# A recurrent block, two attention layers and two MLPs on eight cores: stage one mixes ten steps ahead, first MLP rows are normed within attention, and weights and rows of the next stages are loaded earlier

### Which function is being tuned?

```python
# x: (8, 4096, 1024)
n = layernorm(x); p = shift(n)                       # p: the token before
r, k, v = sigmoid(mix_r(n, p) @ Wr.T), mix_k(n, p) @ Wk.T, mix_v(n, p) @ Wv.T
# scan over tokens, w = exp(-exp(decay)), eu = exp(first)
wkv = (num + eu * exp(k) * v) / (den + eu * exp(k) + 1e-9)
num, den = num * w + exp(k) * v, den * w + exp(k)
x = x + groupnorm(r * wkv) @ Wo.T                    # statistics per head over all tokens
y = layernorm(x)
for l in range(2):
    h = shift_half(y)                                # second half of the channels from the token before
    q, k, v = h @ wqkv[l];  q, k = rotary(l2norm(q)), rotary(l2norm(k))
    y = y + local_attention(q, k, v, window=512) @ wo[l]
    h = layernorm(shift_half(y)) * lg[l] + lb[l]
    a, g = h @ w1[l] + b1[l]
    y = y + (a * gelu(g)) @ w2[l] + b2[l]
out = x + y
```

### What does the change do?

- Stage one: the mix runs ten steps ahead of the scan (nine before), with its norm, transposes and loads a turn further; the wait for the mixed buffer to be free moves behind the subtraction. The tiles move to fixed addresses, and the stage's output goes to DRAM by chunk and partition. GpSimd loads W_o's weights in the last 16 steps.
- W_o stage: its loads two chunks ahead are issued at the start of a chunk, not after its second tile. Attention layer 0's first rows are loaded here; the wl weights of layer 0 are loaded in attention instead.
- Attention: when the last chunk's projections are done, SyncE loads the MLP's first rows and its vectors, and VectorE norms those rows in the second half of the last chunk; the MLP starts with the transposes. To have room, layer 1 has another place for wq and other tiles.

```diff
 # stage one
-        FIRST = -22
+        FIRST = -23
...
-                e.dma_start(out=d["sc_out"][128 * (s % 8):128 * (s % 8 + 1), TC * (s // 8):TC * (s // 8 + 1)],
+                e.dma_start(out=d["sc_out"][s // 8, :, s % 8, :],
...
+                if s >= NS - 2 * DT and s % 2 == 0:
+                    e.wait_ge(a_ap, NT)
+                    g = (s - NS) // 2 + DT
+                    e.dma_start(out=K.wob[:, g, :], in_=d["woT"][128 * g:128 * (g + 1), :]).then_inc(K.wob_ld, 16)
...
-                u = t + 17
+                u = t + 18
...
-                q = t + 9
+                q = t + 10
...
-                        if qc >= 2:
-                            e.wait_ge(p_r, 8 * (qc - 1))
                     e.tensor_sub(df[q % 2][:, :], h[:, qg, 1:TC + 1], h[:, qg, 0:TC]).then_inc(v_df, 1)
...
+                    if qg == 0 and qc >= 2:
+                        e.wait_ge(p_r, 8 * (qc - 1))
                     for m in "rkv":
 # W_o stage
-                e.dma_start(out=ob[c % 2][:, :, :],
-                            in_=d["sc_out"][:, t0:t0 + TC].rearrange("(g p) t -> p g t", p=128)).then_inc(h_ld[c % 2], 16)
+                e.dma_start(out=ob[c % 2][:, :, :], in_=d["sc_out"][c, :, :, :]).then_inc(h_ld[c % 2], 16)
...
+                if c + 2 < NCH:
+                    e.wait_ge(v_y, 8 * (c + 1))
+                    if c:
+                        e.wait_ge(a_ln, 4 * c)
+                    load(c + 2)
...
-                    if i == 1 and c + 2 < NCH:
-                        e.wait_ge(v_y, 8 * (c + 1))
-                        load(c + 2)
...
-            for g in range(DT):
-                e.dma_start(out=wob[:, g, :], in_=d["woT"][128 * g:128 * (g + 1), :]).then_inc(w_ld, 16)
...
-            for g in range(4):
-                e.dma_start(out=wl[:, g, :], in_=d["wol0"][128 * g:128 * (g + 1), :]).then_inc(K.wl_ld, 16)
+            e.memset(K.hb0[0:1, 0, 512:1024], 0.0).then_inc(g_set, 1)
+            e.wait_ge(d_f[0], 64)
+            first_rows(e, d["sc_xf0"], K.hb0, h_ld0)
 # attention
+                if c == NCH - 3:
+                    e.wait_ge(p_p, n0["p_p"] + 8 * NCH)
+                    e.wait_ge(p_w, n0["p_w"] + WORK["v", NCH - 1, 3] + 1)
+                    xs_ld, xu_ld = K.semD[3], K.semD[5]
+                    e.dma_start(out=K.xs0[l][1:128, 0, :], in_=d["sc_xm"][0:127, 512:1024]).then_inc(xs_ld, 16)
+                    e.dma_start(out=K.xs0[l][:, 1, :], in_=d["sc_xm"][127:255, 512:1024]).then_inc(xs_ld, 16)
+                    e.dma_start(out=K.xu0[l][:, :, :],
+                                in_=d["sc_xm"][0:TC2, :].rearrange("(i p) f -> p i f", p=128)).then_inc(xu_ld, 16)
+                    for t, n in ((K.lg, "lg%d"), (K.lb, "lb%d"), (K.b1a, "b1a%d"), (K.b1g, "b1g%d"), (K.b2[l], "b2l%d")):
+                        e.dma_start(out=t[:, :], in_=d[n % l]).then_inc(K.semD[2], 16)
...
+            if l == 1:
+                e.memset(hb[0][0:1, 0, 512:1024], 0.0).then_inc(g_set, 1)
+                first_rows(e, src, hb[0], h_ld0)
...
+                    if c == NCH - 1 and h >= 4:
+                        if h == 4:
+                            e.wait_ge(K.semD[9], 9 * l + 1)
+                            stat(0, 0)
+                            stat(0, 1)
+                            aggr(0)
+                        elif h == 7:
+                            apply(0, 0)
+                            apply(0, 1)
+                        for step in {4: (0, 1, 2), 5: (3, 4, 5, 6), 6: (7, 8)}.get(h, ()):
+                            rstd(0, step)
 # MLP
-            for t, n in ((lg, "lg%d"), (lb, "lb%d"), (b1a, "b1a%d"), (b1g, "b1g%d"), (b2, "b2l%d")):
-                e.dma_start(out=t[:, :], in_=d[n % l]).then_inc(s_ld, 16)
...
-            stat(0, 0)
-            stat(0, 1)
-            aggr(0)
-            for step in range(9):
-                rstd(0, step)
-            apply(0, 0)
-            apply(0, 1)
             spread(0, 0)
```

More of the change, by code:

```diff
@@ L124, in __init__ @@
         self.bias_sb = sb(nc, st, "bias_sb", [128, 8], F32)
-        self.wq = at_(nc, "wq", [128, 8, 1536], BF16, AT_WQ)
+        self.wq = [at_(nc, "wq%d" % l, [128, 8, 1536], BF16, AT_WQ[l]) for l in range(2)]
+        self.xu0, self.xs0, self.hn = [[at_(nc, n + "_%d" % l, [128, 2, m], dt, AT_WQ[l] + kb) for l in range(2)]
+                                       for n, m, dt, kb in (("xu0", 1024, F32, 0), ("xs0", 512, F32, 8), ("hn", 1024, BF16, 12))]
+        self.b2 = [at_(nc, "b2_%d" % l, [128, 1024], F32, AT_WQ[l] + 20) for l in range(2)]
+        self.bst = [at_(nc, "bst_%d" % i, [128, 2, 6], F32, AT_SMALL + 0.375 + i / 16) for i in range(2)]
+        self.mv = at_(nc, "mv", [128, 2, 2], F32, AT_SMALL + 0.5)
+        self.vh, self.xh, self.nb, self.rs = [at_(nc, n, [128, 2], F32, AT_SMALL + 0.53125 + k / 32)
+                                              for k, n in enumerate(("vh", "xh", "nb", "rs"))]
+        self.shf = at_(nc, "shf", [128, 2], I32, AT_SMALL + 0.65625)
+        self.lg, self.lb, self.b1a, self.b1g = [at_(nc, n, [128, m], F32, AT_SMALL + 0.6875 + kb)
+                                                for n, m, kb in (("lg", 8, 0), ("lb", 8, 0.03125), ("b1a", NJ, 0.0625), ("b1g", NJ, 0.15625))]
         self.wl = at_(nc, "wl", [128, 4, 1024], BF16, AT_WL)
@@ L156, in stage_rkv @@
         x_ld, d_out = (x_ld0, x_ld1, x_ld2, x_ld3), (d_out0, d_out1, d_out2)
[L157 to L174, removed]
+        x = [at_(nc, "x%d" % p, [128, 1024], F32, AT_WOB + 4 * p) for p in range(4)]
+        top = [AT_WOB + 16]
@@ new lines, in stage_rkv, with put @@
+        below = [3]
+        def put(name, shape, dtype):
+            kb = (int(np.prod(shape[1:])) * (2 if dtype == BF16 else 4) + 31) // 32 / 32
+            at = below if below[0] + kb <= AT_WOB else top
+            at[0] += kb
+            return at_(nc, name, shape, dtype, at[0] - kb)
+        w = {n: put(n, [128, 8, 1024], BF16) for n in ("wr", "wk", "wv")}
+        w_eu = put("w_eu", [128, 24], F32)
+        hn = [put("hn%d" % p, [128, 1024], F32) for p in range(2)]
+        hT = [put("hTA%d" % p, [128, 8, TC + 1], F32) for p in range(2)]
@@ new lines, in stage_rkv @@
+        bst = [put("bstA%d" % p, [128, 2, 6], F32) for p in range(2)]
+        mv = [put("mvA%d" % p, [128, 2], F32) for p in range(2)]
+        rs = [put("rsA%d" % p, [128, 3], F32) for p in range(2)]
+        df = [put("df%d" % p, [128, TC], F32) for p in range(2)]
+        Bx = {n: [put("B%s%d" % (n, p), [128, 8, TC], BF16) for p in range(2)] for n in "rkv"}
+        ek, eu, ekv = [[put("%s%d" % (n, p), [128, TC], F32) for p in range(2)] for n in ("ek", "eu", "ekv")]
+        er = [put("er%d" % p, [128, TC], F32) for p in range(3)]
@@ L175, in stage_rkv @@
+        nd = [put("nd%d" % p, [128, 2, TC + 1], F32) for p in range(3)]
+        car = put("car", [128, 8, 2, 1], F32)
+        outb = [put("outb%d" % p, [128, TC], BF16) for p in range(3)]
+        junk = put("junk", [128, TC], BF16)
+        asum, qsum = [put(n, [128, 8, NCH], F32) for n in ("asum", "qsum")]
+        fin8 = put("fin8", [128, 48], F32)
         ps_t = [ps_(nc, st, "psT%d" % i, [128, 4, 128]) for i in range(2)]
@@ L190, in sync_f @@
             for t in range(FIRST, NS + 1):
-                n = (t + 19) // 2 + 4
-                if t % 2 and 4 <= n < NT:
+                n = (t + 20) // 2 + 4
+                if t % 2 == 0 and 4 <= n < NT:
                     load(n)
@@ L196, in sync_f @@
                     e.wait_ge(a_cp, s + 1)
-                    e.dma_start(out=d["sc_out"][128 * (s % 8):128 * (s % 8 + 1), TC * (s // 8):TC * (s // 8 + 1)],
-                                in_=outb[s % 3][:, :]).then_inc(d_out[s % 3], 16)
+                    e.dma_start(out=d["sc_out"][s // 8, :, s % 8, :], in_=outb[s % 3][:, :]).then_inc(d_out[s % 3], 16)
             for p in range(3):
@@ L256, in scalar_f @@
                                  AF.Copy).then_inc(a_ev, 1)
-                n = (t + 20) // 2
-                if t % 2 == 0 and 0 <= n < NT:
+                n = (t + 21) // 2
+                if t % 2 and 0 <= n < NT:
                     e.wait_ge(v_ag, n + 1)
@@ L262, in scalar_f @@
                     e.activation(rs[n % 2][:, 0:1], rs[n % 2][:, 2:3], AF.Exp, scale=-0.5).then_inc(a_rs, 1)
-                n = (t + 19) // 2
-                if t % 2 and 0 <= n < NT:
+                n = (t + 20) // 2
+                if t % 2 == 0 and 0 <= n < NT:
                     e.wait_ge(v_nm, n + 1)
@@ L633, with mlp_norm, stat, aggr @@
                "p_av": 64, "v_rc": 64, "v_av": 64, "d_xm": 128}
+PER_LAYER_D = {"w_ld": 512, "w2_ld": 16 * NJ, "s_ld": 80, "xu_ld": 128, "g_set": 9, "v_bn": 64, "v_ag": 32,
+               "v_rs": 13 * NCH2, "v_hn": 64, "p_tp": 32, "v_tp": 128, "p_ag": NJ * NCH2, "a_g": NJ * NCH2,
+               "v_f": NJ * NCH2, "p_w2": NJ * NCH2, "g_x": 32, "v_ev": 64, "d_out": 256}
+def mlp_norm(e, K, l, xs, xu):
```

(72 more changed lines are left out.)

97 lines of the change are left out of this document (30 added, 67 removed).

### Where does the old version spend its time?

How to read it: one execution, slowest core, us unless ns; L and a number is a source line. 1 busy time by engine, 2 the same in 40 slices (tenths; PEclk the granted TensorE clock), 3 DMA queues, 4 the chain that set the end, 5 groups by cost and what they waited for, 6 DMA issues and landing times. The chain is left out here.

```text
span 3806.3 us, 68168 instructions; the slowest of 8 cores (3778.8 to 3806.3 us)
## 1 busy us (share of the span) xinstructions
PE 3248.3 (85%) x23080; PEld 2049.3 (54%) x23080; DVE 1994.3 (52%) x4535; ACT 1429.0 (38%) x2706; POOL 466.5 (12%) x456
## 2 busy tenths in 40 slices
PE   2776776476999949999999997899958999999999
PEld 1332332132444427777777774344426777777776
DVE  4999997374777623333333332677733333333332
ACT  2555554133778701111111111687832222222221
POOL 1222211101000101000000000000011110110111
PEclk9888888688999969999999998999978999999999
DMA  6111000784453652111111104355481121121120
GB/s 141 46 42 43 31 16 16 192 279 120 105 143 110 140 130 56 62 47 38 56 40 45 57 29 101 64 139 134 117 187 59 42 78 51 67 78 47 71 78 23
DMA packets 127588, 316.27 MB, mean 83 GB/s; under 512 B 17602, under 2 KB 50882, under 8 KB 127252
## 3 DMA queue, kind: packets, MB, share of 16 engines
q1 hardware_dynamic: 84564, 236.41, 18.0%
q0 software_dynamic: 42688, 75.50, 11.2%
HBM read 286.69 MB, written 92.27 MB: 100 GB/s over the span
## 5 line engine op out<-in xcount | busy, mean ns | idle before, releaser
L1149 PE MATMUL psM_ag_m<-hT_m,w 128*128 128x256 bf16 x10752 | 1277.7, 273 | 11.0 <-DVE hT_m L1227 10.6
L1149 PEld LDWEIGHTS psM_ag_m<-hT_m,w 128*128 128x128 bf16 x10752 | 1046.9, 98 | 262.9 <-issue 38.7
L1257 DVE SCALAR_TENSOR_TENSOR fsc_m<-psM_ag_m,b1a_m,glx_m 128x256 bf16<-128x256 f32 x704 | 340.4, 484 | 1167.3 <-ACT glx_m L1117 1159.3
L1117 ACT ACTIVATE glx_m<-psM_ag_m,b1g_m 128x256 f32<-128x256 f32 x704 | 335.2, 476 | 1474.4 <-PE psM_ag_m L1149 1434.1
L1164 PE MATMUL psM_acc_m<-w,fsc_m 128*128 128x512 bf16 (+1 forms) x2816 | 712.0, 379 | 0.0
L775 ACT ACTIVATE at<-psA_sim,bnd 128x512 bf16<-128x512 f32 (+1 forms) x608 | 373.5, 682 | 45.8 <-PE psA_sim L821 45.8
L1164 PEld LDWEIGHTS psM_acc_m<-w,fsc_m 128*128 128x128 bf16 (+1 forms) x2816 | 272.6, 98 | 202.4 <-issue 7.2
L870 PE MATMUL psA_p<-hT,wq 128*128 128x512 bf16 x1024 | 255.5, 395 | 11.8 <-ACT rsd L797 7.7
L318 PE MATMUL psk<-Bk,wk 128*128 128x512 bf16 x512 | 133.9, 409 | 89.7 <-DVE Bv L400 89.7
L318 PE MATMUL psv<-Bv,wv 128*128 128x512 bf16 x512 | 145.2, 435 | 74.2 <-DVE ekv L343 74.0
L508 PE MATMUL psB_mm<-wob,yb 128*128 128x512 bf16 x512 | 125.2, 410 | 71.9 <-DVE X L525 40.6
(11 more groups left out here) (155 smaller groups left out, 3901.5 us busy)
## 6 DMA issues: line engine op xcount, KB each, us to landing
xr<-sc_xf SPq DMA_DIRECT2D x64, 512.0 KB, 5.2
sc_xm<-xr SPq DMA_DIRECT2D x64, 512.0 KB, 2.9
xu_m<-sc_xm SPq DMA_DIRECT2D x32, 1024.0 KB, 6.8
w<-w1l POOLq DMA_DIRECT2D x32, 672.0 KB, 8.9
x<-x SPq DMA_DIRECT2D x32, 512.0 KB, 4.0
X<-x SPq DMA_DIRECT2D x8, 2048.0 KB, 19.0
sc_xf<-XF SPq DMA_DIRECT2D x32, 512.0 KB, 12.1
sc_xf<-xu_m SPq DMA_DIRECT2D x32, 512.0 KB, 2.6
```

What stands on the lines that cost most here:

```text
L1117: e.activation(glx[n % 2][0:wj, :], g, AF.Gelu, bias=b1g[lo:lo + wj, j:j + 1]).then_inc(a_g, 1)
L1149: mm = e.matmul(out[:, 256 * part:256 * (part + 1)], w1[:, g, col:col + 128], h[:, g, :], start=(part == 0 and g == 0), stop=(part == 1 an ...
L1257: e.scalar_tensor_tensor(fsc[n % 6][0:wj, :], ps_ag[n % 2][0:wj, 0:256], b1a[0:wj, j:j + 1], glx[n % 2][0:wj, :], ALU.add, ALU.mult).then_ ...
```

### How fast was the old version?

| | before |
|---|---|
| median of 3 runs | 3812.32 us |
| the profiled execution | 3807.94 us |
| its span on the slowest core (cores 3778.8 to 3806.3) | 3806.3 us |
| TensorE matmul busy | 3248.3 us, 85% |
| VectorE busy | 1994.3 us, 52% |
| ScalarE busy | 1429.0 us, 38% |
| mean granted TensorE clock of the cores | 0.937 to 0.941 of full speed |

### What was expected?

Where the change acts, gaps between stages, and VectorE in stage one, were taken as the bound. Terms 50 + 45 + 10 + 20 = 125 us, so 3812 - 125 = about 3690 us, range 3650 to 3738.

### Faster or slower?

The kernel now needs 2.6% less time.

| | before | after |
|---|---|---|
| time of undisturbed runs | 3807.20 to 3812.32 us | 3706.37 and 3713.59 us |
| ratio, 95% interval | | 0.9737 [0.9708, 0.9765] |
| median of all four runs | 3811.85 us | 3806.03 us |
| the profiled execution | 3807.94 us | 3898.48 us |
| its span on the slowest core | 3806.3 us | 3896.9 us (cores 3747.4 to 3896.9) |

The kernel became about 100 us faster, 3710 us against 3810.

A forecast was written before the change was run, and what follows sets the result against it.

The forecast's parts named there:

- The range's upper end: Whole kernel: 3738 us if early loads stall VectorE in attention's last chunk or the W_o stage gains only its weights.
- Stage one, forecast 20: Stage one: half of VectorE's 40.5 us loss to ScalarE put to chunk boundaries; extra lead costs about 3; 20 us won.
- Attention layer 0, forecast 10: Attention layer 0's start: one of two first-row waits of about 24 us goes, second chunk still loads after barrier; 10 us.
- W_o stage, forecast 45: W_o stage: weights wait goes, VectorE's wait shrinks, the two overlap in part and transfers become the limit; 45 us won.
- the 31.3 us wait for the weights: W_o stage: TensorE's wait for its weights, 31.3 us, was claimed to go.
- VectorE's 50.4 us of waiting for stage one's output shrinks: W_o stage: this 50.4 us wait shrinks through loads that start earlier and are laid out in longer pieces.
- transfers become the limit: W_o stage: with DMA engines 0.7 to 0.8 busy, transfers limit the win to 45 us.
- MLP starts, forecast 50: Both MLP starts: loading and norming go, less about 4 us each for crowding; 2 x 25 = 50 us won.
- The 29.6 us of loading and norming: MLP start: the time from the block's beginning at 1371.8 to the first transpose at 1401.4, claimed to go.
- about 4 us each for a crowded DMA and VectorE in the last attention chunk: Last attention chunk: a charge of about 4 us taken off each MLP start's win.
- the 20 us of last stores and barrier ahead of them stay: Ahead of each MLP's loading and norming: 20 us of last stores and barrier claimed to remain.
- The other side: Whole kernel: TensorE's granted clock falls from 0.94 to 0.90, gives back 144 us, ends near 3830; chance of slower 0.02.

### Why was the prediction right in its time, and where its terms were off?

The changed kernel took 3710 us, 100 us less than before (ratio 0.9737, interval 0.9708 to 0.9765). The forecast was 3690 in a range of 3650 to 3738, so it held, with 25 us too much in all: two of its four terms were right, and two too large. The range's upper end was put where the early loads stall VectorE in attention's last chunk, or where the W_o stage gains only its weights, and both came about. **The main cause of the outcome** is that four waits at stage and chunk starts were taken off TensorE's path. With each part undone alone, the kernel took 38 us more without the early norm of the MLP's first rows, about 25 us more with the mix nine steps ahead, and about 25 us more with W_o's weights loaded late; attention layer 0's first rows account for about 9 us by the stretch ahead of them (29.7 to 20.4 us), which no run undid.

**Stage one, forecast 20: right, 22.** The step was that TensorE's waits at chunk starts (89.7 us) don't count as such, because VectorE sets the pace, and that of the 40.5 us that VectorE loses to ScalarE half would go. The wait fell to 17.6, TensorE's waits to 30.2, and the stage from 559.8 to 537.5 us. With the mix nine steps ahead again both waits are back, and the stage takes 559.9 us. A reader who had added the 60 us by which TensorE's chunk starts shrank would have been off by 40: 27 of them came back as TensorE's short waits for VectorE inside the steps (74.0 to 101.4 us).

**Attention layer 0, forecast 10: right, 9.** Of the two waits for first rows, one at each attention layer's start, the first is gone; the other remains at 25.9 us.

**W_o stage, forecast 45: measured 25.** The forecast added the 31.3 us wait for the weights to a part of VectorE's 50.4 us wait for stage one's output, and both fell short. Of the first, 20 us came off (52.6 to 32.5 us from stage one's last matmul to W_o's first), since TensorE then waits 9.7 us for the first scaled tile. The failing step was that "VectorE's 50.4 us of waiting for stage one's output shrinks": it shrank by 15, to 35.8, and the stage itself only from 154.8 to 149.4. The forecast named the reason and then priced it too low: transfers become the limit. Windows (length, busy us of PE, PEld, DVE, ACT, POOL, granted TensorE clock, DMA share, GB/s) of the stage, before:
```profile
704.00:760.00 56.00, 39.41 (x160) 16.68 (x160) 27.69 (x69) 13.50 (x22) 6.36 (x12) 0.84 0.79 202
760.00:815.00 55.00, 39.49 (x160) 16.43 (x160) 33.60 (x88) 17.45 (x30) 0.00 (x0) 0.83 0.89 252
815.00:870.00 55.00, 46.34 (x192) 19.72 (x192) 45.66 (x117) 23.18 (x41) 0.00 (x0) 0.91 0.80 279
```
and after:
```profile
665.00:710.00 45.00, 41.12 (x185) 18.26 (x184) 38.75 (x101) 19.03 (x33) 6.72 (x12) 0.97 1.02 268
710.00:760.00 50.00, 31.25 (x124) 12.79 (x122) 26.11 (x70) 12.56 (x23) 0.00 (x0) 0.84 1.04 264
760.00:811.00 51.00, 43.54 (x189) 18.76 (x187) 40.63 (x104) 22.33 (x39) 0.00 (x0) 0.95 0.93 303
```
The DMA engines went from 0.79 to 0.89 of their time (the forecast read 0.7 to 0.8) to 0.93 to 1.04. So they had a sixth of the stage to give, some 25 us by an estimate from these shares, and the forecast took 45. With the weights loaded late again the first W_o matmul waits for them 37.8 us and the stage's end comes 23 us later, so the weights are nearly all of the win.

**MLP starts, forecast 50: measured 33 by the stretches, 38 by undoing it.** The 29.6 us of loading and norming behind each block's start did go, twice. Two steps failed.

The first was the charge of "about 4 us each for a crowded DMA and VectorE in the last attention chunk". It was 16 and 10 by the heads, out-projections and gaps together (29.6 less the 13 and 20 that were won), about 11 by undoing it. The visible part is VectorE: in order, it met the norm's first instruction before the rows had come and stood 16.0 us in the first layer (30.8 in all, on the slowest core) with the heads' scores behind it, and the last five heads took 29 to 33 us instead of 15.

The second lies deeper: the step that "the 20 us of last stores and barrier ahead of them stay" had the wrong owner. Windows of core 1 (the same columns) around the first MLP's start, before (MLP at 1371.8):
```profile
1310.00:1330.00 20.00, 18.95 (x151) 8.69 (x149) 11.39 (x33) 13.67 (x24) 6.22 (x12) 0.87 1.05 194
1330.00:1350.00 20.00, 16.07 (x113) 8.03 (x114) 9.41 (x27) 5.71 (x10) 3.71 (x7) 0.66 1.03 230
1350.00:1367.00 17.00, 1.46 (x7) 0.43 (x5) 1.57 (x3) 0.00 (x0) 0.00 (x0) 0.68 1.05 262
1367.00:1373.00 6.00, 0.00 (x0) 0.00 (x0) 0.00 (x0) 0.00 (x0) 0.93 (x9) 0.50 0.07 12
```
and after (MLP at 1318.8 on this core):
```profile
1236.00:1256.00 20.00, 18.06 (x140) 8.50 (x137) 10.60 (x34) 13.60 (x23) 10.57 (x20) 0.74 0.83 163
1256.00:1276.00 20.00, 7.38 (x70) 3.39 (x68) 7.19 (x23) 7.16 (x12) 0.00 (x0) 0.79 1.06 208
1276.00:1296.00 20.00, 14.49 (x103) 7.87 (x103) 11.27 (x39) 4.44 (x7) 3.71 (x7) 0.53 0.76 169
1296.00:1316.00 20.00, 5.66 (x18) 1.73 (x16) 3.86 (x6) 0.00 (x0) 0.00 (x0) 0.81 0.92 232
```
Before, the DMA engines were already full from 1310 until some 5 us ahead of the MLP (share 1.03 to 1.05): 7 MB of MLP weights as they land, queued by GpSimd, and attention's last stores. That stretch was a transfer, not a barrier, and the weights were its end: GpSimd, which left the block last, did so 2.1 us after the last packet of its own loads and 8 us after the last one of SyncE's queue, where the stores are. The change put the first rows and vectors, about 2 MB, into it. At the 194 to 262 GB/s of those windows 2 MB are 8 to 11 us per MLP, an estimate, and that is most of the 10 to 16 us given back. Three runs bear on this reading. With the weights issued only when the rows had landed, VectorE's wait and its long heads went, and 30 us of gap with full DMA engines took their place: 3718 us. With the block freed from the last stores as well, the gap stayed at 30: 3714 us. In these two the heads, out-projections and gap together took 60 to 63 us, as in the changed kernel (63.5 and 57.2): the transfers end at much the same time, whichever wait is taken away. With a third of the w2 loads moved into the MLP as well, each gap fell by some 10 us; the last MLP grew by 10, the first not at all: 3710 us. So the end of GpSimd's transfers sets the block's start, but what is moved behind it is not always paid again.

That those 8 to 11 us are the whole loss is not shown: no run left the weights out, and the after trace also has DMA engines partly idle (share 0.76) while GpSimd holds its last loads back for the delayed heads.

**The other side.** A lower granted TensorE clock, 0.94 to 0.90, as the busier kernel's price, would have given 3830 us. In the runs of 3706 and 3714 us the mean granted clock of the cores is 0.950 to 0.956 against 0.937 to 0.941 before: it rose.

### What carries over to other kernels?

Work pulled ahead of a stage's start is worth the wait that it ends minus what it takes from the stage it is put into. Read that stage's DMA share by windows first; at a share near 1, as here, what is put in can come back as time at the end. An instruction placed early on an engine that works in order needs its data to have landed by then, or all that stands behind it waits too. Issuing its load just ahead of a bulk prefetch was not enough here (33.0 us to land); holding the prefetch until it had landed was (12.8 us), though that alone won no time, because the transfers then set the end. When a gap ends with a block's start, look at which engine came last and at what its queue was still moving, before calling it a barrier.

### What did the runs show of the hardware?

- A small load can be held up by bulk loads of another engine. The 1 MB of first rows, issued by SyncE less than 3 us before GpSimd's weights, landed 33.0 us after issue on core 1; with the weights held until it was in, 12.8 us. The Trainium skill's page "DMA: Bandwidth & Descriptors", section "Issuing engines are not separate DMA queues", says that loads started by different engines run on the same 16 DMA engines and interleave. This case's traces agree, with these two numbers.
- GpSimd did not leave a block while loads that it queued were in flight. With the block freed from the last stores it came to the end of its own instructions at 1282.4 us, with nothing left to compute, and opened the next block 38 us later; in all eight traces, on every core, its end of the attention block came 2.0 to 3.9 us after the last packet of its own loads. With seven loads fewer the gap was 10 us shorter. Part of what looks like barrier time is thus the tail of GpSimd's prefetch.
- Issuing is not landing: fifteen w2 loads cost GpSimd 8.0 us to issue, while the median of the w2 loads landed 22.6 us after issue in the changed kernel.
